# Pacing the gathers of a two-layer graph network by TensorE's steps, and its dense chunks by the gathers

## The edit

GpSimd's loop over the groups gets three waits in each group from the sixth on: before gather 2 for the `place` of the group three earlier, before gather 4 for the look-up that ends TensorE's preceding step, and before gather 6 for the `sum_rows` of the group two earlier. Behind each wait it counts up a new semaphore, `gathers_paced`. Each dense chunk of TensorE's step now waits, by its place among the step's chunks (four portions), until GpSimd has begun the preceding step's group, or has come to gather 2, 4 or 6 of it.

```diff
@@ -86,6 +86,7 @@
 KEYS_AT = (2, 19, 27, 49, 73, 97, 121, 145)
 MOST_KEYS = 10
 OVERS_AT = 15
+PACED_FROM = 2
 
 OPEN = (8, 18, 27, 36, 46, 54, 59)
 QUOTA = {1: (1, 1, 1), 2: (1, 1, 1), 3: (2, 1, 2), 4: (3, 2, 2), 5: (3, 3, 3), 6: (6, 6, 6)}
@@ -498,6 +499,7 @@
         edges_ready = sem("edges_ready")
         idx_ready = sem("idx_ready")
         gathers_begun = sem("gathers_begun")
+        gathers_paced = sem("gathers_paced")
         first_indexed = sem("first_indexed")
         types_ahead_loaded = sem("types_ahead_loaded")
         ahead_step = sem("ahead_step")
@@ -810,12 +812,21 @@
             nc.gpsimd.iota(key_iota_f, pattern=[[1, KEYS], [0, 2]], base=0, channel_multiplier=0,
                            allow_small_or_imprecise_dtypes=True).then_inc(consts_ready, 1)
 
-            def gather_group(indexed, step, s, chunks, rows):
+            def gather_group(indexed, step, s, chunks, rows, behind_sums=False):
 
                 pool.wait_ge(indexed, step + 1)
 
                 pool.sem_inc(gathers_begun, 1)
                 for j in range(chunks):
+                    if behind_sums and j == 2:
+                        pool.wait_ge(group_summed, step - 2 + FREE)
+                        pool.sem_inc(gathers_paced, 1)
+                    elif behind_sums and j == 4:
+                        pool.wait_ge(coefs_ready, step + U * OFF)
+                        pool.sem_inc(gathers_paced, 1)
+                    elif behind_sums and j == 6:
+                        pool.wait_ge(rows_read, step - 1 + FREE)
+                        pool.sem_inc(gathers_paced, 1)
                     pool.indirect_dma_start(gathered_rows[:, s, j, 0:D], None, rows,
                                             bass.IndirectOffsetOnAxis(ap=idx[:, s, j:j + 1], axis=0)
                                             ).then_inc(rows_gathered[s], 16)
@@ -827,9 +838,11 @@
             early = load_early(pool)
             with pool.If(early == 1):
                 pool.sem_inc(counts_reset, 1)
-                with pool.Fori(1, GATHERED) as i:
+                for step in range(U, PACED_FROM * U):
+                    gather_group(idx_ready, step, step % U, CH, x[:, :])
+                with pool.Fori(PACED_FROM, GATHERED) as i:
                     for s in range(U):
-                        gather_group(idx_ready, i * U + s, s, CH, x[:, :])
+                        gather_group(idx_ready, i * U + s, s, CH, x[:, :], True)
                 gather_group(idx_ready, GSTEPS, 0, TAIL, x[:, :])
             passes = load_passes(pool)
 
@@ -1236,6 +1249,14 @@
                 if 4 * h + n == chunks:
                     last.then_inc(coefs_ready, count)
 
+            def wait_for_gather(step, v):
+
+                if step >= PACED_FROM * U:
+                    if v > 1:
+                        pe.wait_ge(gathers_paced, 3 * (step - PACED_FROM * U) + v // 2)
+                    else:
+                        pe.wait_ge(gathers_begun, step + 1)
+
             def sum_chunk(q, j):
 
                 n = q * DENSE + j
@@ -1453,8 +1474,14 @@
                     taken = turned_before(i - 1)
                     chunks = [(unit // U, j) for unit in BUILDS_AT.get(step, []) for j in DENSE_OF[unit % U]]
                     ahead = 0 if step in APPLIED_BEFORE else 2
-                    for q, j in chunks[:ahead]:
-                        sum_chunk(q, j)
+
+                    def sum_chunks(first, end):
+
+                        for n, (q, j) in list(enumerate(chunks))[first:end]:
+                            wait_for_gather(step - 1, n * CH // len(chunks))
+                            sum_chunk(q, j)
+
+                    sum_chunks(0, ahead)
 
                     if taken and s == 0:
                         pe.wait_ge(self_added, 2 * taken)
@@ -1466,13 +1493,11 @@
                     if step in APPLIED_BEFORE:
                         use_coefs(step)
                         apply_first(APPLIED_BEFORE[step])
-                    for q, j in chunks[ahead:5]:
-                        sum_chunk(q, j)
+                    sum_chunks(ahead, 5)
                     if i >= MANY_FROM:
                         pe.wait_ge(unit_added, BEGUN[step])
                     place(step - 2)
-                    for q, j in chunks[5:]:
-                        sum_chunk(q, j)
+                    sum_chunks(5, len(chunks))
 
                     use_coefs(step)
                     if step in APPLIED_AFTER:
```

## The computation

```python
coeff = w_comp[etype]
msg_b = einsum('ei,bio->ebo', h[src], weight)
msg = einsum('ebo,eb->eo', msg_b, coeff) * edge_norm[:, None]
x1 = layernorm(x + relu(segment_sum(msg, dst) + bias))
deg = segment_sum(ew, dst); norm = (1 / deg)[dst] * ew      # with self loops of weight 1
y = layernorm(x1 + segment_sum(norm[:, None] * (x1 @ W)[src], dst) + b)
```

## Where the time went without the edit

| | before |
|---|---|
| median of 3 runs | 2019.72 us (2018.01 to 2028.93) |
| the profiled execution | 2019.25 us, span 2017.4 us |
| TensorE busy | 1651.9 us (82%) |
| VectorE (DVE) busy | 1375.4 us (68%) |
| GpSimd busy | 1432.3 us (71%) |
| ScalarE busy | 983.9 us (49%) |
| mean granted TensorE clock | 0.926 |

### Profiler output for the unedited kernel

The page is one execution under the profiler, slowest core; times in us unless marked ns, Lnnn a source line. Parts: engine busy times, 40 slices in busy tenths (PEclk is TensorE's granted clock), DMA queues, the critical chain, the costliest instruction groups (busy, mean ns, idle before and its releaser), DMA issues.

```text
span 2017.4 us, 65359 instructions
## 1 busy us (share of the span) xinstructions
PE 1651.9 (82%) x24156; PEld 1283.4 (64%) x24156; DVE 1375.4 (68%) x3752; ACT 983.9 (49%) x2453; POOL 1432.3 (71%) x1522
## 2 busy tenths in 40 slices
PE   4599998877677877788787888889899888889876
PEld 3467667655555655666565666677777767777744
DVE  6755667766686676776686767768677567667446
ACT  4354565645454544555455545545545445445203
POOL 6577677777777777777777777777777777766640
PEclk8799999888899988889899999999899998999988
DMA  7121213444455544455554455563455544554694
GB/s 158 35 44 35 42 36 97 147 138 143 154 156 155 168 122 121 121 161 157 140 162 115 119 146 150 158 162 117 141 161 168 145 125 112 140 151 124 208 359 156
DMA packets 192668, 274.77 MB, mean 136 GB/s; under 512 B 66386, under 2 KB 137475, under 8 KB 186471
## 3 DMA queue, kind: packets, MB, share of 16 engines
q1 hardware_dynamic: 100928, 156.26, 23.1%
q0 software_dynamic: 47936, 49.18, 13.4%
q10 hardware_dynamic: 43495, 65.20, 10.5%
HBM read 173.51 MB, written 97.00 MB: 134 GB/s over the span
## 4 chain that ended last, share of the span: by engine, by line
PE 40%; POOL 27%; issue 14%; DVE 7%; ACT 5%; ACTq 3%; DMA 3%; DVEq 1%; POOLq 0%; SPq 0%
POOL gathered_rows L819 27%; PE coefs_ps L1342 5%; PE node_ps L1250 5%; PE dense_ps L1250 4%; PE coefs_ps L1376 4%; PE types_ps L1250 4%; PE sums_ps L1250 3%; ACT room L1047 3%; PE coefs_ps L1330 3%; DMA gathered_rows<-in_x,idx 2%; PE sums_ps L1282 2%; DVE first_room L1874 2%; PE sums_ps L1270 2%; ACTq L676 2%; PE node_ps L1260 1%
## 5 line engine op out<-in xcount | busy, mean ns | idle before, releaser
L819 POOL DMA_INDIRECT gathered_rows<-in_x,idx x1491 | 1412.4, 947 | 510.6 <-issue 444.6
L1874 DVE TENSOR_TENSOR first_room<-first_room,dve_ps 128x1024 bf16<-128x1024 bf16 x693 | 432.3, 677 | 0.9
L1047 ACT COPY room<-dense_ps 128x294 f32 x462 | 200.0, 433 | 328.5 <-PE dense_ps L1250 252.6
L1923 DVE TENSOR_TENSOR dve_ps<-coefs_ps,edges 128x32 f32<-128x32 f32 (+1 forms) x187 | 36.2, 194 | 406.2 <-PE coefs_ps L1234 398.5
L1250 PE MATMUL dense_ps<-first_room 128*128 128x245 bf16 (+1 forms) x1386 | 244.5, 286 | 44.3 <-DVE first_room L1874 44.0
L1047 ACT COPY room<-node_ps 128x294 f32 x462 | 200.0, 433 | 158.9 <-PE dense_ps L1250 43.3
L1250 PE MATMUL sums_ps<-first_room 128*128 128x245 bf16 (+2 forms) x1386 | 258.0, 295 | 0.0
L1250 PE MATMUL types_ps<-first_room 128*128 128x245 bf16 (+1 forms) x1386 | 251.4, 293 | 0.0
L1868 DVE TENSOR_TENSOR first_room<-dve_ps,first_room 128x1960 bf16<-128x1960 f16 (+4 forms) x272 | 251.0, 943 | 0.0
L1250 PE MATMUL node_ps<-first_room 128*128 128x245 bf16 (+1 forms) x1386 | 243.7, 285 | 0.0
L1047 ACT COPY room<-sums_ps 128x294 f32 x462 | 203.2, 440 | 81.4 <-ACT room L1047 50.5
(11 more groups left out here) (307 smaller groups left out, 2597.7 us busy)
## 6 DMA issues: line engine op xcount, KB each, us to landing
acc_room<-block_table ACTq DMA_DIRECT2D x115, 374.5 KB
gathered_rows<-in_x,idx POOLq DMA_INDIRECT x1491
type_rows<-in_edge_type SPq DMA_DIRECT2D x248, 96.0 KB
block_table<-room SPq DMA_DIRECT2D x12, 1872.5 KB
block_table<-room SPq DMA_DIRECT2D x13, 1498.0 KB
block_table<-room SPq DMA_DIRECT2D x8, 2247.0 KB
acc_room<-block_table ACTq DMA_DIRECT2D x45, 321.0 KB
block_table<-room SPq DMA_DIRECT2D x11, 1123.5 KB
```

The lines of the kernel that those rows point to most:

```text
L819: pool.indirect_dma_start(gathered_rows[:, s, j, 0:D], None, rows, bass.IndirectOffsetOnAxis(ap=idx[:, s, j:j + 1], axis=0)).then_inc(rows ...
L1047: nc.scalar.copy(blocks_out[:, q % 2, :, bass.ds(offset, nodes)], dense_ps[j % 4][:, 0:nodes * TILES].rearrange("p (w h) -> p h w", h=TILE ...
L1874: last = nc.vector.tensor_tensor(lo_hot[:, w, q0:q1, :, :], lo_hot[:, 2, q0:q1, :, :], part_of_weights(w), ALU.mult)
```

## Timing with the edit

The kernel now needs 0.66% more time.

The change made the kernel slower: 2034.46 us median (2028.54 to 2036.77) against 2020.09 us (2017.18 to 2028.93) for the kernel before, ten runs each. The ratio is 1.0066, with a 95% interval of 1.0052 to 1.008; on another chip it was 1.0073 (1.0051 to 1.0095). A ratio is worked out from all runs and can differ by up to 0.0008 from the quotient of the two medians. The profiled execution took 2027.88 us, less than any of the ten runs, so its trace holds 8.6 us of the 14.

What follows compares the result with a forecast made beforehand. It took GpSimd and TensorE to bind nearly together, GpSimd saturated from 1100 us and TensorE towards the end. 2019.7 + 10 + 4 - 4 gave about 2030 us, lowered to 2026 us for possibly fewer stalls, range 2003 to 2054 us.

Steps and rivals of the forecast that it cites:

- The direction and the lead of the gathers: GpSimd could be almost two groups ahead; the waits shorten this, and stalls where it is saturated are never won back.
- Where the stalls would be: Five places where GpSimd is saturated, at 2 us each, plus 4 us lost again by TensorE behind them.
- five stalls of 2 us each: On GpSimd where it is saturated, at steps with 16 dense chunks or a transform: 10 us in the sum.
- 4 us lost behind them: On TensorE, behind GpSimd's five stalls: 4 us lost again, added to the sum.
- lead of four to six gathers: Gathers 4 to 7 of a group wait for TensorE's preceding step, taking away about four to six gathers, 5 to 7.5 us.
- starved of gathers for 9.8 us: TensorE, in the 300 us from 1100 on: only 9.8 us in three waits for gathers, while busy for 256 us.
- GpSimd's counts and waits vanish in its gap: The added waits and counts on GpSimd should vanish in the 0.31 us issue gap behind each gather.
- TensorE's waits seldom bind: Rows land up to 5.4 us late, so by `sum_rows` GpSimd is already several gathers into the next group.
- A higher clock gives back 4 us: Spread dense chunks raise TensorE's granted clock (0.95 and 0.96), giving back about 8 us at most; half was counted.
- the prediction's sum of about 2030 us: The whole kernel: 2019.7 us plus 10 and 4 us of stalls, less 4 us from the clock.
- the 2026 us forecast: The whole kernel: set below the sum as the stalls may be fewer; slower by over 0.5% had chance 0.42.

## Review

### Why the prediction was right, and what it left out

**The main cause.** The kernel lost 14 us (ratio 1.0066), and about half of it comes from GpSimd's waits: alone they cost 1.0033, by a stall near 155 us, for the look-up behind 9.3 us of TensorE's products, which GpSimd could not win back for 1,350 us, and by waits behind 1590 us. The other half comes with the wait instructions in front of TensorE's dense chunks, and not from what they hold back. With a count reached long before in each of them, beside the same gather waits, the ratio was still 1.006. How much they cost is less sure: one such wait per chunk with GpSimd untouched cost 1.0031, the real chunk waits alone 1.0017, the real ones from group 30 on added 0.0007 to the gather waits there (1.0018 to 1.0025), and three such waits per chunk cost nothing (0.9998). So 1.0033 and 1.0031 add up to 1.0064, near the 1.0066 measured, but the second half isn't known to better than about 0.001, and why it is there is not shown.

**The direction and the lead of the gathers: right.** The prediction said that a shorter lead of GpSimd over TensorE makes stalls that a saturated GpSimd can't win back. With the gather waits alone the kernel took 2028.0 us. In the trace of the whole change one stall for the look-up, 5.85 us near 155 us where 2.42 us were lost before, was carried through 1,350 us: group 15 began 3.3 us late and group 150 3.5 us late. With the gather waits begun only behind it, at group 30, their ratio was 1.0018 and no longer 1.0033, and with the whole change begun there it was 1.0025 (1.0012 to 1.0039) and no longer 1.0066 (1.0052 to 1.008).

**Where the stalls would be: partly wrong.** It took five stalls of 2 us each from the saturated stretch and 4 us lost behind them. From group 30 to group 150 (339 to 1539 us) there was none, in any trace: not one idle time before a gather above 0.33 us. The stalls were ahead of it, near 155 us, and behind it, where TensorE sets the pace. In between GpSimd was too close ahead for the new waits to bind: at each `sum_rows` from group 34 to 143 it had begun 1 to 8 gathers beyond that group, and 1 to 9 in the kernel before, 3.8 in the mean in both. So in most steps there was no lead of four to six gathers to take away. The prediction read that TensorE was starved of gathers for 9.8 us from 1100 to 1400 us; its idle time at `sum_rows` there has a second row, with no releaser:

```profile
PE sums_ps L1270 <- issue: 8.2, 3, 4.2
```

With it TensorE waited up to 18.0 us there, another sign that it ran close behind GpSimd. The sum of the stalls, 10 + 4 us, was too high for this half: 1.0033 is 6.7 us.

**GpSimd's counts and waits vanish in its gap: right.** The gap between two gathers that nothing holds up was 0.30 us before and after, also ahead of the gathers that have a wait and a count in front.

**TensorE's waits seldom bind: right, and yet they cost.** This is the step that failed. The prediction counted what the waits hold back, and took the instructions as free. With all of them already met, beside the same gather waits, the ratio was 1.006 where the whole change had 1.0073 on that chip; with one met wait per chunk and GpSimd untouched it was 1.0031. This term, 3 to 7 us by these experiments, is absent from the sum.

**A higher clock gives back 4 us: wrong.** Spreading the dense chunks was to keep TensorE's gaps short and its clock high. The mean granted clock was 0.926 before and 0.927 after, and TensorE's idle time at `sum_rows` grew from 141.5 to 161.7 us, its longest wait from 8.3 to 9.6 us.

**That the time came near: in part luck.** The stalls were put 7 us too high, the clock gave back none of its 4 us, and the 3 to 7 us of the wait instructions were missing. These errors partly cancel, so that the prediction's sum of about 2030 us came within 5 us of the 2034 us measured; the 2026 us forecast was a guess below that sum.

**What stays open.** Why one met wait per chunk costs 1.0031 and three, with twice the added packets of instructions, 0.9998. The two runs shared a chip, so it isn't the chip. What the traces show is a regularity. The granted clock may be another part: from 1455 to 1655 us it was 1.00 in the kernel before and with three waits, the two fastest, and 0.97 to 0.99 in all nine others, and in the kernel with one wait it went to 1.2 GHz for 3.4 us right behind such a pause. As an estimate, 3.4 us at half the clock cost up to 1.7 us. These are single executions, and no run set the clock apart. Of the gather waits' half, 3 to 4 us are the early stall; the rest, 0.0018, falls behind 1500 us and was not split further.

### What to carry to other kernels

Where one engine is saturated over most of the span, look for pauses ahead of that stretch first: an extra stall of 3.4 us near 155 us was still there at 1500 us. A lead of buffers is worth keeping through the longest run of work of the engine that frees them, here 9.3 us of products in one piece; a wait put on something behind that piece gives the lead away. And a synchronisation in a long unrolled stream isn't free just because it never waits: try it with waits that are already met, and judge an effect of a few tenths of a per cent by more than one variant, as here one met wait per chunk cost 1.0031 and three cost nothing.

### What the runs showed of the hardware

Extra waits on TensorE lengthen its instruction stream and what is loaded while the kernel runs. One wait per chunk added 1,728 instructions and 0.11 MB of instruction packets (3.18 to 3.29 MB). The Trainium skill, "Perfetto Trace Analysis", section "The 4-stage abstract model", says that an instruction has 64 bytes. An estimate from that figure gives 0.11 MB for 1,728 of them, and the trace agrees.

TensorE's pauses right behind such packets are regular. In eleven traces it had thirteen pauses of 0.5 to 2.7 us at the products of blocks whose next product waits for nothing, and all thirteen ended 1.3 to 1.6 us behind a packet's landing. GpSimd issued a gather in 0.94 us with a gap of 0.30 us, and a wait already met with a count in that gap didn't lengthen it.

The Trainium skill, "Perfetto Trace Analysis", section "Identifying Dependency Chains", says that an instruction with waits on several engines may have separate semaphore instructions put in front of it, which hold the further conditions. The traces here show what instructions in front can do to a reading: the wait for VectorE ahead of a dense chunk had its releaser in the kernel before (4.0 us near 527 us) and none with one wait instruction added in front (5.3 us near 533 us). With three in front it had its releaser again: that kernel has 46.4 us in the row for VectorE and no row of "issue" at its dense chunks. A new row of "issue" is therefore no proof of new idle time; the old row beside it has to be read with it.
